# Graph layer: seeds and reads in bank order, row counts in sixteens, and a comparison with numbers in PSUM

## The edit

It does four things. ScalarE's cycle seeds one bank of ps_c, rounds one bank of ps_h, and then does the same for the other, instead of both seeds and then both roundings. VectorE's cycle makes h_lo ahead of ea_lo. The numbers 0 to 127 are copied once into a free part of a PSUM bank, and sel is compared with that copy. The table has 6,272 rows, so that its last store has 128 rows, and each transfer of the last 106 rows in the normalization is made as one of 96 and one of 10.

```diff
+        iota_ps = ps_mb[:, 0, 2 * WINS:2 * WINS + WIN]
...
+        def norm_parts(c):
+
+            first = c * P * NR
+            if c < NCHUNKS:
+                return [(slice(0, P), NR, slice(first, first + P * NR))]
+            whole = NREST // 16 * 16
+            return [(slice(0, whole), 1, slice(first, first + whole)), (slice(whole, NREST), 1, slice(first + whole, N))]
...
-                m = min(P, N - t * P)
+
                 sp.wait_ge(table_biased, t + 1)
-                sp.dma_start(node_table[t * P:t * P + m, :], tab_out[0:m, t % TS, :]).then_inc(table_stored[t % TS], 16)
+                sp.dma_start(node_table[t * P:(t + 1) * P, :], tab_out[:, t % TS, :]).then_inc(table_stored[t % TS], 16)
...
             def store(c):
-                q, (rows, R, at) = c % NS, norm_rows(c)
+                q = c % NS
 
                 sp.wait_ge(n_applied, c + 1)
-                sp.dma_start(out[at, :].rearrange("(p r) f -> p r f", r=R), n_sum[0:rows, q, 0:R, :]).then_inc(n_stored[q], 16)
+                for rows, R, at in norm_parts(c):
+                    sp.dma_start(out[at, :].rearrange("(p r) f -> p r f", r=R), n_sum[rows, q, 0:R, :]).then_inc(n_stored[q], 16)
...
-            def seed_core(q, first=False):
-                for half in range(2):
-                    if not first:
-
-                        act.wait_ge(msg_done, q * 2 + (half - 1))
-                    nc.scalar.activation(ps_c[:, half * 2:half * 2 + 2, :], b2_b[:, half * 2:half * 2 + 2, :],
-                                         ACT.Copy).then_inc(c_seeded, 1)
-
-            def hidden_high(q, p):
-                act.wait_ge(h_first, q + 1)
-                nc.scalar.activation(h_hi[:, p, 0], ps_h[:, 0], ACT.Relu).then_inc(hhi_done, 1)
-                act.wait_ge(h_ready, q + 1)
-                nc.scalar.activation(h_hi[:, p, 1], ps_h[:, 1], ACT.Relu).then_inc(hhi_done, 1)
+            def seed_core(q, half, first=False):
+                if not first:
+
+                    act.wait_ge(msg_done, q * 2 + (half - 1))
+                nc.scalar.activation(ps_c[:, half * 2:half * 2 + 2, :], b2_b[:, half * 2:half * 2 + 2, :],
+                                     ACT.Copy).then_inc(c_seeded, 1)
+
+            def hidden_high(q, p, half):
+                act.wait_ge((h_first, h_ready)[half], q + 1)
+                nc.scalar.activation(h_hi[:, p, half], ps_h[:, half], ACT.Relu).then_inc(hhi_done, 1)
...
-                if n >= 1:
-                    seed_core(q - 1, first=n == 1)
                 if n >= 2:
 
                     act.wait_ge(core_ready, q - 1)
-                hidden_high(q, i % 2)
+                for half in range(2):
+                    if n >= 1:
+                        seed_core(q - 1, half, first=n == 1)
+                    hidden_high(q, i % 2, half)
...
+                    nc.vector.tensor_copy(iota_ps, iota_row[:]).then_inc(iota_set, 1)
...
-                nc.vector.tensor_tensor(sel[:, p], iota_row[:, None, :].to_broadcast([P, TPQ, WIN]),
+                nc.vector.tensor_tensor(sel[:, p], iota_ps[:, None, :].to_broadcast([P, TPQ, WIN]),
                                         rel[:, :, None].to_broadcast([P, TPQ, WIN]), ALU.is_equal).then_inc(sel_ready, 1)
...
+                hidden_low(q, p)
                 if not last:
                     ea_low(q + 1, 1 - p, h, j)
-                hidden_low(q, p)
                 if n >= 2:
                     msg_low(q - 2)
```

More of the change, by code:

```diff
@@ L60, in gnn_program @@
     assert NT == XC * XCHUNKS and 0 < NREST <= P and QPG < TAIL < RING
-    node_table = nc.dram_tensor("node_table", (N, 2 * H), F32).ap()
+    node_table = nc.dram_tensor("node_table", (NT * P, 2 * H), F32).ap()
     node_sum = nc.dram_tensor("node_sum", (SUM_ROWS, H), F32).ap()
@@ L174, in gnn_program @@
         passes_known = sem("passes_known")
+        iota_set = sem("iota_set")
         windows_set = sem("windows_set")
@@ L353, in load_x @@
             def load_x(c):
-                rows, R, at = norm_rows(c)
-                sp.dma_start(x_rows(c)[0:rows, 0:R, :], x[at, :].rearrange("(p r) f -> p r f", r=R)).then_inc(n_x_loaded[c], 16)
+                for rows, R, at in norm_parts(c):
+                    sp.dma_start(x_rows(c)[rows, 0:R, :], x[at, :].rearrange("(p r) f -> p r f", r=R)).then_inc(n_x_loaded[c], 16)
             def load_sum(c):
-                q, (rows, R, at) = c % NS, norm_rows(c)
+                q = c % NS
                 if c >= NS:
                     sp.wait_ge(n_stored[q], 16 * (c // NS))
-                sp.dma_start(n_sum[0:rows, q, 0:R, :], node_sum[at, :].rearrange("(p r) f -> p r f", r=R)).then_inc(n_loaded[q], 16)
+                for rows, R, at in norm_parts(c):
+                    sp.dma_start(n_sum[rows, q, 0:R, :], node_sum[at, :].rearrange("(p r) f -> p r f", r=R)).then_inc(n_loaded[q], 16)
             def store(c):
-                q, (rows, R, at) = c % NS, norm_rows(c)
+                q = c % NS
                 sp.wait_ge(n_applied, c + 1)
-                sp.dma_start(out[at, :].rearrange("(p r) f -> p r f", r=R), n_sum[0:rows, q, 0:R, :]).then_inc(n_stored[q], 16)
+                for rows, R, at in norm_parts(c):
+                    sp.dma_start(out[at, :].rearrange("(p r) f -> p r f", r=R), n_sum[rows, q, 0:R, :]).then_inc(n_stored[q], 16)
             sp.wait_ge(h_ready, (more + 1) * QUADS - 2 * RING)
@@ L383, in _ @@
             for q in range(NS):
-                sp.wait_ge(n_stored[q], 16 * ((NC + NS - 1 - q) // NS))
+                sp.wait_ge(n_stored[q], 16 * ((NC + NS - 1 - q) // NS + (q == NCHUNKS % NS)))
         @block.scalar
@@ L480, in _ @@
                 q = ps * QUADS + QUADS
-                seed_core(q - 1)
+                for half in range(2):
+                    seed_core(q - 1, half)
                 msg_high(q - 2)
@@ L853, in dve_cycle @@
                     select(q - 2, p, dst_rel[:, bass.ds(o * TPQ - 2 * TPQ, TPQ)], first=n <= 3)
+                hidden_low(q, p)
                 if not last:
                     ea_low(q + 1, 1 - p, h, j)
-                hidden_low(q, p)
                 if n >= 2:
                     msg_low(q - 2)
+            dve.wait_ge(iota_set, 1)
             more = passes(dve)
@@ L894, in moments @@
                 q = c % NS
-                dve.wait_ge(n_loaded[q], 16 * (c // NS + 1))
+                dve.wait_ge(n_loaded[q], 16 * (c // NS + len(norm_parts(c))))
                 for r in range(R):
@@ L964, in add_beta @@
                 v = x_rows(c)[0:rows, 0:R, :]
-                dve.wait_ge(n_x_loaded[c], 16)
+                dve.wait_ge(n_x_loaded[c], 16 * len(norm_parts(c)))
                 nc.vector.tensor_tensor(v, v, beta_b[0:rows, None, :].to_broadcast([rows, R, H]), ALU.add).then_inc(n_xb_done, 1)
```

## What the kernel has to compute

```python
ei   = concat([x[src], edge_attr])                 # (106250, 320)
core = relu(ei @ W1 + b1) @ W2 + b2                # (106250, 256)
gate = sigmoid(ei @ Wg + bg)
agg  = segment_sum(gate * core, dst, 6250)
out  = layernorm(agg + x) * gamma + beta
return layernorm(x + out)
```

## Where the time went without the edit

| What | Value |
|---|---|
| Runs before: median of 3 (lowest, highest) | 1495.25 us (1494.97, 1501.47) |
| The profiled execution: its own time, its span | 1496.42 us, 1494.6 us |
| PE busy, share of the span | 1365.2 us, 91% |
| DVE busy | 1153.8 us, 77% |
| ACT busy | 1156.4 us, 77% |
| POOL busy | 1037.2 us, 69% |
| The 832 gathers on POOL: busy, mean | 898.5 us, 1080 ns |
| sel on DVE, 178 of them between 200 and 1300 us: mean | 688 ns |
| Granted TensorE clock, 200 to 1300 us | 1.00 |

### One profiled run, no edit

One profiled execution on the slowest core, in us unless ns is written; L12 is line 12 of the kernel. 1 busy time (PEld: TensorE's weight loads), 2 busy tenths in 40 slices (PEclk: granted clock), 3 DMA queues, 4 the chain that ended last, 5 costly groups with the idle time before them and its releaser, 6 DMA issues.

```text
span 1494.6 us, 54833 instructions
## 1 busy us (share of the span) xinstructions
PE 1365.2 (91%) x21772; PEld 1316.0 (88%) x21772; DVE 1153.8 (77%) x2065; ACT 1156.4 (77%) x1721; POOL 1037.2 (69%) x912
## 2 busy tenths in 40 slices
PE   6959999999999999999999999999999999999500
PEld 4749999999999999999999999999999999999400
DVE  3536888877888777787878888878887887877797
ACT  2118888888888888888888888888888888888478
POOL 1437777777777777777777777777777777777100
PEclk9979999999999999999999999999999999999755
DMA  8977777777777777777777777777777777778543
GB/s 286 327 236 213 203 200 197 197 198 197 200 198 197 197 197 197 198 198 197 197 198 198 200 198 198 197 198 199 197 196 198 198 199 199 198 199 283 154 150 135
DMA packets 125196, 303.52 MB, mean 203 GB/s; under 512 B 18924, under 2 KB 57286, under 8 KB 125045
## 3 DMA queue, kind: packets, MB, share of 16 engines
q0 software_dynamic: 76640, 227.34, 57.4%
q1 hardware_dynamic: 48229, 75.48, 16.0%
q10 hardware_dynamic: 288, 0.26, 0.1%
HBM read 274.48 MB, written 34.93 MB: 207 GB/s over the span
## 4 chain that ended last, share of the span: by engine, by line
PE 78%; POOL 8%; DVE 5%; issue 4%; DMA 3%; ACT 1%; POOLq 0%; SPq 0%; ACTq 0%; DVEq 0%
PE ps_cb L652 37%; PE ps_sb L644 12%; PE ps_hb L636 9%; PE ps_gb L639 8%; POOL gat L997 7%; PE ps_hb L626 6%; PE ps_hb L552 4%; DMA node_table<-n_sum 1%; DVE n_sum L934 1%; DVE n_sum L921 1%; POOL node_sum L1010 1%; DVE n_bn L897 1%; PE ps_cb L602 1%; DMA gat<-node_table,src_idx 1%; DMA x_raw<-in_xT 1%
## 5 line engine op out<-in xcount | busy, mean ns | idle before, releaser
L997 POOL DMA_INDIRECT gat<-node_table,src_idx x832 | 898.5, 1080 | 273.5 <-issue 252.6
L652 PE MATMUL ps_cb<-w_hi,h_lo 64*128 64x256 f32 x3264 | 494.8, 292 | 2.2 <-DMA gat<-node_table,src_idx 0.8
L652 PE MATMUL ps_cb<-w_hi,h_hi 64*128 64x256 f32 x3264 | 495.7, 291 | 0.0
L652 PE MATMUL ps_cb<-w_lo,h_hi 64*128 64x256 f32 x3264 | 474.7, 278 | 0.0
L644 PE MATMUL ps_sb<-m_hi,sel 64*128 64x256 f32 x1632 | 424.6, 291 | 0.0
L807 DVE TENSOR_TENSOR msg<-ps_cb,gate 128x512 f32<-128x512 f32 x416 | 268.0, 686 | 200.3 <-PE ps_cb L652 195.8
L644 PE MATMUL ps_sb<-m_lo,sel 64*128 64x256 f32 x1632 | 404.1, 278 | 0.0
L419 ACT ACTIVATE ps_cb<-b_b 128x512 f32<-128x512 f32 x416 | 249.3, 602 | 187.4 <-DVE msg L807 178.4
L652 PEld LDWEIGHTS ps_cb<-w_hi,h_lo 64*128 64x128 f32 x3264 | 319.9, 185 | 32.4 <-issue 20.8
L652 PEld LDWEIGHTS ps_cb<-w_lo,h_hi 64*128 64x128 f32 x3264 | 323.1, 185 | 0.0
L652 PEld LDWEIGHTS ps_cb<-w_hi,h_hi 64*128 64x128 f32 x3264 | 321.9, 185 | 0.0
(11 more groups left out here) (107 smaller groups left out, 2897.0 us busy)
## 6 DMA issues: line engine op xcount, KB each, us to landing
ea_raw<-in_eaT SPq DMA_DIRECT2D x138, 192.0 KB
gat<-node_table,src_idx POOLq DMA_INDIRECT x832
node_table<-n_sum SPq DMA_DIRECT2D x48, 256.0 KB, 7.3
n_sum<-node_sum SPq DMA_DIRECT2D x16, 384.0 KB, 3.7
out<-n_sum SPq DMA_DIRECT2D x16, 384.0 KB, 2.5
x_raw<-in_xT SPq DMA_DIRECT2D x6, 896.0 KB, 11.2
node_sum<-in_x SPq DMA_DIRECT2D x6, 896.0 KB
n_x<-in_x SPq DMA_DIRECT2D x8, 384.0 KB, 9.5
```

The costliest lines, as they stand in the source:

```text
L652: return nc.tensor.matmul(ps_c[:, bank * 2 + t, :], a[rows, p, bank, c, t * P:(t + 1) * P], w[rows, c, :], start=False, stop=(k == 11 and ...
L997: nc.gpsimd.indirect_dma_start(gat[:, i, t, :], None, node_table, bass.IndirectOffsetOnAxis(ap=src_idx[:, col:col + 1], axis=0)).then_inc( ...
```

## A guess before measuring

Two loops at nearly the same pace, VectorE with TensorE and GpSimd's gathers, bound the kernel at 6.18 us a quad; 0.15 to 0.18 us over 206 quads (31 to 37 us) plus about 3 us outside gave 1,462 us, between 1,445 and 1,487.

## Timing with the edit

Change in run time: -2.6%.

The kernel after takes 1456.62 us (median of 4 runs, 1455.73 to 1457.21) against 1495.11 us before: a ratio of 0.9742, with a 95% interval of 0.9729 to 0.9755. The execution that was profiled took 1455.73 us, with a span of 1453.7 us. The medians differ by 38.5 us and the profiled spans by 40.9 us, since the profiled execution before was 1.3 us above its median and the one after was the fastest of its four.

A forecast was written before the change was run, and what follows sets the result against it.

The forecast's parts named there:

- The loop through ea_lo and h_lo: Main loop, VectorE and TensorE: taking ea_lo out returns TensorE's stall of 0.15 to 0.25 us, leaving about 6.0 us a quad.
- GpSimd must follow: Main loop, gathers: 0.54 us of each quad is delay; sel from PSUM may remove a third, leaving about 6.0 us.
- Outside the loop: Outside the main loop: the whole-row table store and split 106-row transfers give about 3 us more, by estimate.
- The other side: Main loop: ea_lo and m_lo, not sel, delay gathers, which stay at 6.2 us a quad or worse; about 1,497 us; no separate chance.

## Review

### Why the prediction was right, and where its sizes were off

**The main cause.** The gain comes from the new order on ScalarE and VectorE. VectorE's work from the product with the gate to the end of h_lo, and TensorE's from there to the next core product, are one loop; ea_lo stood in it, and TensorE stood idle at its end. With the order alone changed the kernel took 1475.74 us against 1494.83 us, 19 us less. That was half to two thirds of the 30.9 us that the main loop gains with the whole change: with the order new, the gathers of GpSimd were too slow by a little, because sel, VectorE's comparison of target numbers, held them up as long as both its operands were in SBUF. With the order, the whole-row table store, the split transfers and the numbers in SBUF the kernel took 1464.65 us, and with a fourth of the gathers left out of that kernel 1457.94 us, the time of the whole change (1456.62 us).

**The loop through ea_lo and h_lo.** The prediction said that TensorE would give back a stall of 0.15 to 0.25 us a quad, leaving about 6.0 us. The main loop became 30.9 us shorter, 0.15 us a quad: from one quad's product with the gate to the next it is 6.03 us on average between 200 and 1300 us, where it was 6.18 us. VectorE's chain from that product to the end of h_lo became only 0.20 us shorter (3.77 to 3.57 us) though ea_lo had taken 0.47 us of it, since h_lo's second half now waits 0.20 us for the second h_hi. TensorE no longer waits for either: it is busy for all 1,100 us of that window (1,098.65 us before, with the stall inside its matmuls), and it alone makes up the chain there. So a still shorter chain would have brought nothing; this was not tried. That ScalarE's half of the order is needed for VectorE's half was argued from the row of the first h_hi and not tried alone.

**GpSimd must follow.** This was right as a mechanism and wrong in how it was sized. The prediction took the pace of 6.18 us, less 5.64 us for undisturbed gathers and issues, as 0.54 us of delay that GpSimd needs a quad, and let a third of it go with sel. But that delay is whatever fills the cycle that others set, and depends on where in it the gathers fall: with sel from PSUM alone a gather still took 1079 ns on average, held by m_lo instead, and the kernel took 1493.28 us against 1494.83 us. With three gathers for four, the kernel before took 1492.91 us in one run. So GpSimd, which never paused and stood in 7% of the chain, had set nothing before the change. The prediction also laid the gather of 1.44 us to sel and ea_lo together, but ea_lo had no part in it: all 119 gathers that began while sel ran before the change ended 0.81 to 0.82 us after sel, with ea_lo behind it. GpSimd's limit was only touched with the new order, and there sel from PSUM was worth 8 us by the medians (6 to 17 us by single runs).

By the Trainium skill (SBUF — State Buffer, section "Who interferes with whom") a VectorE instruction with two inputs in SBUF contends with a GpSimd instruction that reads SBUF, and one with at most one input there, outside VectorE's two-port modes, does not. The traces agree. Worked out from the starts and durations in the timelines: of the gathers between 200 and 1300 us, those that began while sel ran took 0.95 us on average with the numbers in PSUM (114 gathers), 1.19 us with them in SBUF in the otherwise same kernel (149) and 1.38 us before (119); those that began during m_lo, which has two SBUF inputs in every kernel, took 1.24 to 1.45 us in the kernels with all their gathers.

**Outside the loop.** The step that was mis-sized is the 3 us for the whole-row store and the split transfers. The whole-row store alone brought 5.1 us (5.4 us in the profiles), and the split of the 106-row transfers 2.3 us, which was read from the profiles and not run alone (from the first read-back to the end it is 81.9 to 82.2 us in the five kernels without it and 79.7 to 79.8 us in the three with it). The row for it was there: the profile before has the table's last store landing after 7.40 us. Beside 7.3 us, the page's median of the 48 stores of 128 rows, that looks ordinary, but with 128 rows this last one landed after 2.02 us.

**The sum.** The prediction's terms, 31 to 37 us and 3 us, give 1,455 to 1,461 us, and its forecast of 1,462 us stands just outside them. The loop gave the low end, 30.9 us, and the rest 5.4 and 2.3 us where 3 us were expected; together these are 38.6 us, and the medians differ by 38.5 us. So part of the closeness is luck: what the loop gave less than the middle of its range, the rest gave more.

**The other side**, by which the gathers' delays come from ea_lo and m_lo and not from sel, so that they go on holding the pace, did not come for the whole change. With sel from PSUM alone the delays did move to m_lo and the gathers stayed at 1079 ns, but nothing waited for them. In the kernel after, a gather that begins early in m_lo takes 1.86 us; that happens once in three quads (61 times in 183, as at 711.46, 729.57 and 747.59 us), and the chain of that kernel has no gathers.

### What to carry to other kernels

Follow the engines around one cycle and add up the loop that closes on itself; an instruction in it that nobody in the loop needs (here the remainder of the next quad's edge features) costs its whole length until something else binds. An engine that never pauses and shows up in the chain is not yet the limit: thin out its work alone and see whether the time moves, since its instructions can stretch to fill the cycle. When one change frees a loop, look for what becomes the limit next and change both in one go; alone, the second change measured next to nothing (a ratio of 0.9989), and with the first it was worth 8 us.

### What the runs showed of the hardware that was not expected

A gather held up by a VectorE instruction with two SBUF inputs ended about 0.82 us after that instruction's end (after m_lo: 711.27 + 1.23 = 712.50 and 711.46 + 1.86 = 713.32; after sel: 717.56 and 718.38), and not a fixed time after its own start. Between 200 and 1300 us of the kernel before this is so for all 238 gathers that began during sel or m_lo, with 0.81 to 0.83 us. A few hundredths of a microsecond decide whether it is held: with the new order and the numbers in SBUF, the 32 gathers that began in the first 0.03 us of sel took 0.94 to 0.95 us, like those that met nothing, and the 9 that began 0.03 to 0.04 us after sel's start took 1.46 to 1.47 us. As a held gather waits for an end, it falls into step with VectorE's cycle; that this is why the mean stayed at 1079 ns when one of the two causes was taken away is a reading of these rows and was not tried.

The last store of 106 rows used few of the DMA engines. The DMA share of the kernel before in 40 equal slices from 1489.2 to 1494.6 us, in tenths:

```profile
DMA  0002999999921020010111111101111111000000
```

The nines are a store of 384 rows (384 KB), about 1.1 us; the row of ones behind them is the 106 rows (106 KB), about 3.1 us at a tenth of the engines. In the kernel after the same two, the second split into 96 and 10 rows, from 1450.5 to 1453.7 us:

```profile
DMA  0000000066996989999996478974100000000000
```

By the Trainium skill (DMA: Bandwidth & Descriptors, section "Why a DMA increments its semaphore by 16 and not by 1") a transfer is spread over the largest number of engines, up to 16, that divides the slowest dimension of both its sides. For 106 rows that makes 2, for 96 or 128 rows 16. The trace agrees: two of sixteen is 0.125, and the slices show one tenth, against four to nine tenths for the 96 and 10 rows.
